# Rounding the second batch's quantised rows on VectorE in a cross-attention and Hadamard FFN kernel

### What is the reference?

```python
def quant_dequant_act_1x128(x):          # the weight form has one peak per 128x128 block
    amax = max(abs(xb), axis=-1)         # xb: x in blocks of 128 columns
    safe = maximum(amax, 1e-4)
    q = (xb * (448.0 / safe)).astype(float8_e4m3fn)
    return q.astype(float32) * (safe / 448.0)

x = x + einsum('emk,enk->emn', quant_act(layernorm(x)), quant_weight(ctx))
z = layernorm(x)
h = fwht(silu(z @ W1.T) * (z @ W3.T))    # H = 2048, Walsh-Hadamard transform
out = x + h @ W2.T
```

### Which lines change?

For the second batch (`b == 1`), `quantise` issues the two rounding operations on VectorE, behind the two that form `mb`, and signals `q_done` itself. GpSimd's eight `round_tile` calls of that batch are left out, so the all-reduce of `peaks` now follows `root_x(1)` directly. Batches 0, 2 and 3 are rounded on GpSimd as they were.

```diff
             def round_tile(b, u):
                 n, k = b * NQ + u, u % 2
                 v = first_zn[u - TI] if b == 0 and u >= TI else zb[:, k, :]
-                pool.wait_ge(v_done, n + 1)
+                pool.wait_ge(v_done, (n if b == 0 else n - NQ) + 1)
...
             block_max(1)
             root_x(1)
-            for u in range(TI):
-                round_tile(1, u)
-            round_tile(1, TI)
-            round_tile(1, TI + 1)
             pool.wait_ge(peaks_done, 1)
             nc.gpsimd.partition_all_reduce(gpeaks[:], peaks[:], P, RMAX).then_inc(gpeaks_done, 1)
-            for u in range(TI + 2, NQ):
-                round_tile(1, u)
             for kb in range(KC):
                 add_side(1, kb)
...
                 nc.vector.tensor_scalar(mb[:, k, :], mb[:, k, :], LEAST_NORMAL, ROUNDER, ALU.max,
-                                        ALU.mult).then_inc(v_done, 1)
+                                        ALU.mult).then_inc(v_done if b != 1 else dve_step, 1)
+                if b == 1:
+
+                    dve.wait_ge(dve_step, step.next())
+                    nc.vector.tensor_tensor(v, v, mb[:, k, :], ALU.add).then_inc(dve_step, 1)
+                    dve.wait_ge(q_in[u % 4], 16 * (n // 4))
+                    dve.wait_ge(dve_step, step.next())
+                    nc.vector.tensor_tensor(qb[:, u % 4, :], v, mb[:, k, :], ALU.subtract).then_inc(q_done, 1)
```

### What did one profiled run look like?

The page is one execution under the profiler, slowest core; times in us unless marked ns, Lnnn a source line. Parts: engine busy times, 40 slices in busy tenths (PEclk is TensorE's granted clock), DMA queues, the critical chain, the costliest instruction groups (busy, mean ns, idle before and its releaser), DMA issues.

```text
span 611.1 us, 7095 instructions
## 1 busy us (share of the span) xinstructions
PE 569.2 (93%) x2530; PEld 255.4 (42%) x2530; DVE 352.8 (58%) x815; ACT 210.0 (34%) x381; POOL 119.8 (20%) x105
## 2 busy tenths in 40 slices
PE   2886789999797999999999999999999999999997
PEld 1532234444332444444444444444444444444443
DVE  6975748888788837786775048777662022222100
ACT  1766767888470511233213011332221022222000
POOL 2763600332203404351000015430000000000000
PEclk9897879999897999999999999999999999999999
DMA  8999679898701042030003121010012000000000
GB/s 293 254 262 299 150 200 205 180 202 201 158 1 34 19 106 84 17 95 10 1 1 81 40 86 35 9 27 1 1 35 69 35 0 1 0 2 1 18 18 34
DMA packets 87763, 49.91 MB, mean 82 GB/s; under 512 B 65712, under 2 KB 74160, under 8 KB 87472
## 3 DMA queue, kind: packets, MB, share of 16 engines
q1 hardware_dynamic: 79472, 45.27, 29.0%
q10 hardware_dynamic: 8256, 4.19, 2.8%
HBM read 25.33 MB, written 8.39 MB: 55 GB/s over the span
## 4 chain that ended last, share of the span: by engine, by line
PE 71%; DVE 11%; DMA 7%; ACT 6%; issue 3%; SPq 2%; POOL 0%; ACTq 0%
PE ps_g L456 22%; PE ps_d L507 22%; PE ps_u L456 21%; DVE wn L990 2%; DMA w_mixed_dram<-h_hi 2%; PE ps_x L436 2%; DMA ring<-in_L_ffn_W_dram 2%; PE ps_u L406 2%; PE ps_g L396 1%; DMA x_sb<-w_mixed_dram 1%; DVE x_sb L931 1%; DMA w<-in_L_ffn_W_dram 1%; DVE w2s L1015 1%; DVE h_lo L1010 1%; ACT w2s L659 1%
## 5 line engine op out<-in xcount | busy, mean ns | idle before, releaser
L456 PE MATMUL ps_g<-zt,w 128*128 128x512 f16 x768 | 180.4, 386 | 6.0 <-DMA w<-wn 4.4
L456 PE MATMUL ps_u<-zt,w 128*128 128x512 f16 x768 | 176.5, 379 | 0.0
L507 PE MATMUL ps_d<-w2s,h_hi 128*128 128x512 f16 x512 | 154.0, 383 | 1.7 <-DVE x_sb L1050 1.3
L456 PEld LDWEIGHTS ps_g<-zt,w 128*128 128x128 f16 x768 | 75.7, 99 | 100.4 <-DMA w<-wn 6.3
L456 PEld LDWEIGHTS ps_u<-zt,w 128*128 128x128 f16 x768 | 75.1, 98 | 91.3 <-DVE ps_d L1003 1.0
L507 PE MATMUL ps_d<-w2s,h_lo 128*128 128x512 f16 x256 | 97.8, 382 | 0.0
L1003 DVE SCALAR_TENSOR_TENSOR ps_d<-hid,hid_sc,ps_u 128x512 f32<-128x512 f32 x64 | 48.2, 753 | 79.0 <-PE ps_u L456 65.8
L674 ACT CAST h_hi<-ps_d 128x512 f16<-128x512 f32 x64 | 37.3, 583 | 151.8 <-DVE ps_d L1003 151.8
L667 ACT ACTIVATE hid<-ps_g,silu_sc 128x512 f32<-128x512 f32 x64 | 43.8, 684 | 100.4 <-PE ps_g L456 100.4
L507 PEld LDWEIGHTS ps_d<-w2s,h_hi 128*128 128x128 f16 x512 | 49.8, 98 | 64.4 <-issue 5.4
L931 DVE SCALAR_TENSOR_TENSOR x_sb<-ps_x,coef,x_sb 128x128 f32<-128x128 f32 x224 | 61.4, 343 | 13.6 <-PE ps_x L436 13.6
(11 more groups left out here) (106 smaller groups left out, 397.7 us busy)
## 6 DMA issues: line engine op xcount, KB each, us to landing
ring<-in_L_ffn_W_dram SPq DMA_DIRECT2D x32, 256.0 KB, 3.2
ctx_sb<-in_ctx_dram SPq DMA_DIRECT2D x16, 256.0 KB, 4.1
x_sb<-in_x_dram SPq DMA_DIRECT2D x16, 256.0 KB, 3.9
w<-in_L_ffn_W_dram SPq DMA_DIRECT2D x16, 256.0 KB, 6.8
out_dram<-x_sb SPq DMA_DIRECT2D x16, 256.0 KB, 2.0
w_mixed_dram<-h_hi ACTq DMA_DIRECT2D x2, 1024.0 KB, 9.2
w_mixed_dram<-w2s ACTq DMA_DIRECT2D x2, 1024.0 KB, 13.9
w<-w_mixed_dram SPq DMA_DIRECT2D x2, 1024.0 KB, 6.9
```

What stands on the lines that cost most here:

```text
L456: last = nc.tensor.matmul(bank, w13[:, w, wt, j * P:(j + 1) * P], zt[:, z, :], start=n == 0, stop=n == 3 * KC - 1)
L507: last = nc.tensor.matmul(ps_d[:, i % 2, :], ht[:, at:at + P], cols(w2s_f16, (2 * c + s) * D, D), start=n == 0, stop=n == 3 * HC - 1)
```

### How long did it take before?

| | before |
|---|---|
| median of three runs | 607.77 us (606.08 to 609.74) |
| the profiled execution | 612.9 us, span 611.1 us |
| TensorE matmul busy | 569.2 us (93%) |
| VectorE busy | 352.8 us (58%) |
| ScalarE busy | 210.0 us (34%) |
| GpSimd busy | 119.8 us (20%) |
| chain that ended last | PE 71%, DVE 11%, DMA 7%, ACT 6%, issue 3% |

### What was expected?

VectorE, with hardly any idle time, delays weights TensorE waits for in the first gate phase, and TensorE bounds the rest. 1.0 us (last hidden steps) + 1.3 (last two units) gave about 2.3 us later: 610.0 us, range 605.5 to 613.5.

### Faster or slower?

New time over old: 1.0065, so slower.

The kernel was slower: 612.46 us (610.0 to 614.38, 12 runs) against 608.31 us before (604.56 to 611.91, 12 runs), ratio 1.0065 with a 95% interval of 1.0042 to 1.0088, which is 2.6 to 5.4 us.

The account below looks back on a forecast made before the run.

Parts of the forecast that it names:

- the delay that the six units of steps 5 to 11 bring to the gate phase: First gate phase: late steps' weights, and TensorE's steps 14 and 15, come 4 x 0.6 + 2 x 0.4, some 3 us, later.
- the wait of the last hidden products for TensorE: End of first gate phase: last hidden steps wait for TensorE's later matmuls, about 1 us later than before, losing most gain.
- A context unit was to cost a net 0.6 us: VectorE, steps 5 to 8: each unit's two added operations cost about 1.4 us, net 0.6 us without GpSimd's interference.
- The relief: VectorE beside GpSimd's rounding: without it the tiny operation falls from 0.80 to 0.17 us, the low weight pair from 2.42 to 1.4.
- The units of steps 9 and 11 were to cost a net 0.4 us each: VectorE, steps 9 and 11: about 1.4 us of rounding per unit, net 0.4 us each without GpSimd's interference.
- The all-reduce of the peaks was to be ready at once: GpSimd after the peaks: with no rounding ahead, the all-reduce is ready at once, where it began 5.05 us late before.
- The scales were to come 2 us earlier and the last hidden steps only 1 us later: Second weight's scales: about 2 us earlier despite the 3 us delay; last hidden steps about 1 us later, waiting for TensorE.
- The last two units were to add 1.3 us: VectorE, before it takes the first product away: the last two units together add 1.3 us, for which TensorE waits.
- The sum: Whole kernel: 1.0 us from the last hidden steps plus 1.3 from the last two units, about 2.3 us later to the end.
- The strongest way to the other side: Weight chain slack takes up the 3 us, the 5.05 us are won whole, only the last units' cost stays: about 604 us.

### Why was the prediction right or wrong?

The forecast was 610.0 us, about 2.3 us slower, in a range of 605.5 to 613.5 us, with the largest chance (0.50) on no difference over 0.5%. The kernel took 612.46 us, within the range and slower by 0.65%. The direction was right; the size came out a little over half of the measured one, and the outcome held likeliest did not come. That the time fell into the range was in part luck: the delay that the six units of steps 5 to 11 bring to the gate phase was priced at 3 us and measured 5.5, and the wait of the last hidden products for TensorE, which takes back part of the all-reduce's gain, was priced at 3 us and measured 1.1, so that the two errors all but cancelled.

**The main cause.** VectorE is full in steps 5 to 8 of the first gate phase, and these steps stretch from 5.50 to 6.40 us when it also rounds the four context units. With only those four moved the kernel took 611.72 us, ratio 1.0060, practically the whole of the measured 1.0065. With only the four x units moved it took 608.77 us, ratio 1.0014, since an all-reduce that no longer stands behind GpSimd's rounding pays for them. The path is VectorE, the low parts of the weights, the transposing queue, TensorE: TensorE's waits for weights in this phase went from 4.4 to 8.6 us. Behind the phase VectorE itself carries the delay on, as it splits the second weight and takes the first product away, for which TensorE waits.

**A context unit was to cost a net 0.6 us.** This step failed in size: it cost 0.86 us, 3.45 us in four. The two rounding operations were priced well, 1.41 us from start to next operation against the 1.4 forecast, and some 0.1 us more came ahead of them, as the first of them waits for the whole of `mb`. The relief, the time VectorE gains when GpSimd no longer holds its operations up, was priced too high: at about 0.8 us a unit, where 1.5 - 0.86 leaves some 0.6. Part of it turned into VectorE's own wait of 0.26 us for ScalarE's copy.

**The units of steps 9 and 11 were to cost a net 0.4 us each.** This held for the second of them and failed for the first. The stretch from step 9's to step 12's hidden product grew by 2.08 us. The relief counted here was that of the weight pair (two operations that form the low parts of a step's weights), 2.42 us before and 1.41 after. For the unit of step 11 it came through: from the low part of step 11's hidden product to step 12's hidden product it was 5.88 us before and 6.38 after, 0.50 more. For the unit of step 9 it did not. From step 9's hidden product to that low part it was 14.46 us before (135.16 to 149.62) and 16.04 after (133.69 to 149.73), 1.58 more, the unit's rounding whole. The next thing did not wait for the second half of the pair. The timeline of SyncE's queue, before:

```profile
141.95 1.23 SPq L294 DMA_TRANSPOSE w<-wn  x1
143.23 0.58 SPq L287 DMA_DIRECT2D ring<-in_L_ffn_W_dram  x1
143.85 1.23 SPq L294 DMA_TRANSPOSE w<-wn  x1
145.13 0.58 SPq L287 DMA_DIRECT2D ring<-in_L_ffn_W_dram  x1
```

and after:

```profile
141.96 1.23 SPq L294 DMA_TRANSPOSE w<-wn  x1
143.24 0.58 SPq L287 DMA_DIRECT2D ring<-in_L_ffn_W_dram  x1
143.86 1.23 SPq L294 DMA_TRANSPOSE w<-wn  x1
145.14 0.58 SPq L287 DMA_DIRECT2D ring<-in_L_ffn_W_dram  x1
```

The weight pair starts at 141.18 us before and 141.19 after, and lasts 2.42 and 1.41 us, and the queue issues the same entries at the same moments: it needs 1.9 us for the first half's transpose and load, by when the second half is there in either case. VectorE then waited for ScalarE, and ScalarE for a load of weights: 0.56 us ahead of the tiny operation at 149.15 us before, 1.86 us ahead of the one at 149.26 us after. The size of this wait scatters: the same stretch was 14.2 to 14.5 us in the four kernels that round these two units on GpSimd, and 15.78, 16.04 and 16.92 us in the three that round them on VectorE.

**The all-reduce of the peaks was to be ready at once.** This was right, and shown twice: it started 0.13 us after the peaks were complete (157.82 to 157.95 us), and with a tiny GpSimd addition of 0.19 us put ahead of it, it started 5.2 us after them again and the kernel took 615.04 us, ratio 1.0130. The profile's view by line has the pool configuration entry for the all-reduce at 156.9 us before, the all-reduce itself at 162.67; after, the entry is at 104.7, right behind the last ordinary operation, and what the wait consisted of was over before the peaks came. The Trainium skill, GPSIMD Engine Reference, section Instruction dispatch, puts a code load of about 6 us on the first call to freshly loaded library code; this case's 5.8 us between entry and all-reduce agrees.

**The scales were to come 2 us earlier and the last hidden steps only 1 us later.** The scales of the second weight matrix follow from the peaks; a delay of 3 us and a gain of 5.05 us were to meet here. This step failed in both terms. The delay up to step 12's hidden product was 5.53 us (3.45 + 2.08), and of the all-reduce's 4.9 us only 4.05 came through, as VectorE was busy with low parts of weights until 159.65 us, though the all-reduce was over at 158.33 us. From the first unit to the scaling by `rowmul` it took 50.57 us before and 52.05 after, so the scales came 1.5 us later. Steps 14 and 15 then waited 0.97 and 0.82 us for TensorE, and step 15's hidden product came 2.5 us later (60.78 to 63.32 us from the first unit), where 1 us was forecast.

**The last two units were to add 1.3 us.** They took 1.51 us more in the changed kernel (7.37 to 8.88 us from the first of them to the coefficients, which are formed from both), and with them alone moved the kernel took 609.54 us, ratio 1.0031. Of the 1.51 us some 0.9 us was offset by a shorter split of the second weight ahead of them (8.38 to 7.48 us), which the sum left out. It belongs to the early all-reduce: the split took 7.48 us in both kernels where the all-reduce was early and 8.37 to 8.38 us where it was late, wherever the units were rounded.

**The sum.** Forecast were 1.0 + 1.3 = 2.3 us. On VectorE it was 2.54 us from the first unit to step 15's hidden product and 0.61 us from there to the addition that takes the first product away, 3.15 us in all (77.49 to 80.64), against 2.6 to 5.4 us in the measured times. The strongest way to the other side that was named, slack in the weight chain that takes up the delay, does not exist: the four context units alone gave a delay of 3.34 us at the first product and 3.6 us in the time.

What stays open is small. In the profiled executions the stretch from TensorE's first product behind this addition to the second batch's gate phase was 34.61 us before and 33.42 after, because TensorE's clock, granted at 0.50 (1.2 GHz) behind its 4 us of idleness, came back sooner: it was 0.50 in the windows from 192 to 196 us and 0.62 in the next before, and 0.50 from 192 to 194 us and 0.96 in the next after. With the rounding of the last two units left on GpSimd it was 34.62 us in one kernel and 33.24 in another, so it does not hang on that part of the change. Whether such stretches differ between the two kernels on average cannot be read from one profile each.

### What carries over to other kernels?

When work moves from a slow helper engine to a full one, the path pays the work's length less only that relief for which something on the path waits: a shortened operation behind which another engine or a queue sets the next start returns nothing. Price the step by its whole period (5.50 to 6.40 us here), not by the sum of changed durations. And a gain beside the purpose of a change should be tried alone: keeping the context units on GpSimd and moving only the x units also gives the early all-reduce, at ratio 1.0014 (0.9990 to 1.0038), which is no gain over the kernel before either.

### What did the runs show of the hardware?

- When GpSimd changed from an ordinary operation to the partition all-reduce with the peaks already there, or nearly, it sat idle for 5.91 to 6.54 us in between, however short the ordinary one was (5.98 us behind one of 1.53 us, 5.91 behind one of 0.19 us). This time ran from the end of the ordinary operation, and not only from the semaphore of the peaks: where GpSimd had been idle for 53 us, or for 25 us with only the x units moved, the all-reduce started 0.13 to 0.14 us after the peaks.
- A VectorE operation of 128x2 elements took 0.80 us when it met a GpSimd addition, and ended with it (115.99 and 115.97 us), where it takes 0.16 to 0.17 us alone. The Trainium skill, SBUF — State Buffer, section "SBUF: two separate sides", describes the port pair that the two engines share as an exclusive lock held for a whole instruction; the trace agrees for this operation.
- Of two dependent 128x512 additions on VectorE the second started 0.80 us after the first, where the operation behind it, which waits for nothing of it, came 0.61 us after it (116.13, 116.93 and 117.54 us).
